# Linear attention in a three-stage kernel: the next chunk's projections laid between the heads of this one

**Profile.** The page is one execution under the profiler, slowest core; times in us unless marked ns, Lnnn a source line. Parts: engine busy times, 40 slices in busy tenths (PEclk is TensorE's granted clock), DMA queues, the critical chain, the costliest instruction groups (busy, mean ns, idle before and its releaser), DMA issues.

```text
span 2480.0 us, 34886 instructions
## 1 busy us (share of the span) xinstructions
PE 2357.7 (95%) x13326; PEld 1936.0 (78%) x13344; DVE 1661.3 (67%) x2662; ACT 1104.0 (45%) x1683; POOL 52.7 (2%) x29
## 2 busy tenths in 40 slices
PE   5999869998976999999999999999999999999999
PEld 3676668887865888888888888888888888777777
DVE  6666577788756756566657586666576666857764
ACT  3333343333326454454544454445454545445452
POOL 0000010011000000000000000000000000000000
PEclk8999979999986999999999999999999999999999
DMA  9776320000012211121111111111111111111211
GB/s 371 280 284 262 139 73 10 10 18 10 10 39 79 68 52 64 56 64 51 60 43 64 43 60 47 58 49 52 51 56 44 54 61 52 43 47 52 82 38 43
DMA packets 49249, 188.38 MB, mean 76 GB/s; under 512 B 7248, under 2 KB 7504, under 8 KB 45008
## 3 DMA queue, kind: packets, MB, share of 16 engines
q1 hardware_dynamic: 49104, 186.36, 21.3%
HBM read 177.95 MB, written 8.39 MB: 75 GB/s over the span
## 4 chain that ended last, share of the span: by engine, by line
PE 65%; DVE 3%; ACT 1%; issue 1%; DMA 0%; SPq 0%; ACTq 0%; DVEq 0%
PE ff_ps_down L83 11%; PE ff_ps_down L85 11%; PE ff_ps_down L84 11%; PE ff_ps_up L83 10%; PE ff_ps_up L85 10%; PE ff_ps_up L84 10%; PE ff_ps_lead L1284 1%; DVE ff_stats L1631 0%; PE ff_ps_lead L1276 0%; PE ff_ps_up L1304 0%; ACT ff_h_raw L1459 0%; DVE r_lo L1703 0%; DMA ff_stage<-x_scratch 0%; DVE x_res L1774 0%; PE ff_ps_up L1284 0%
## 5 line engine op out<-in xcount | busy, mean ns | idle before, releaser
L83 PE MATMUL ff_ps_up<-r_hi,ff_up_hi 128*128 128x512 f32 x1120 | 450.4, 402 | 13.2 <-ACT ff_stage L1500 12.3
L85 PE MATMUL ff_ps_up<-r_hi,ff_up_lo 128*128 128x512 f32 x1120 | 438.7, 392 | 0.0
L84 PE MATMUL ff_ps_up<-r_lo,ff_up_hi 128*128 128x512 f32 x1120 | 438.2, 391 | 0.0
L83 PE MATMUL ff_ps_down<-ff_down_hi,ff_hid_hi 128*128 128x512 f32 x864 | 339.9, 393 | 0.0
L85 PE MATMUL ff_ps_down<-ff_down_hi,ff_hid_lo 128*128 128x512 f32 x864 | 336.6, 390 | 0.0
L84 PE MATMUL ff_ps_down<-ff_down_lo,ff_hid_hi 128*128 128x512 f32 x864 | 336.2, 389 | 0.0
L1779 DVE SCALAR_TENSOR_TENSOR x_res<-ff_ps_down,ff_share,x_res 128x512 f32<-128x512 f32 x256 | 191.7, 749 | 187.1 <-PE ff_ps_down L85 184.4
L1760 DVE TENSOR_TENSOR ff_hid_lo<-ff_stage,ff_hid_hi 128x512 fp32r<-128x512 f32 x320 | 220.7, 690 | 138.3 <-ACT ff_stage L1520 136.0
L83 PEld LDWEIGHTS ff_ps_up<-r_hi,ff_up_hi 128*128 128x128 f32 x1120 | 212.2, 190 | 58.5 <-issue 11.6
L85 PEld LDWEIGHTS ff_ps_up<-r_hi,ff_up_lo 128*128 128x128 f32 x1120 | 211.5, 189 | 44.9
L84 PEld LDWEIGHTS ff_ps_up<-r_lo,ff_up_hi 128*128 128x128 f32 x1120 | 211.9, 189 | 42.6
(11 more groups left out here) (272 smaller groups left out, 4257.0 us busy)
## 6 DMA issues: line engine op xcount, KB each, us to landing
passing<-up_w SPq DMA_DIRECT2D x80, 512.0 KB, 3.4
passing<-down_w SPq DMA_DIRECT2D x80, 512.0 KB, 3.4
xa_ctxT<-ctxT SPq DMA_DIRECT2D x16, 2056.0 KB, 8.2
passing<-ctxN SPq DMA_DIRECT2D x8, 2048.0 KB, 13.4
xa_ctxN<-ctxN SPq DMA_DIRECT2D x8, 2048.0 KB, 13.1
passing<-attn_w SPq DMA_DIRECT2D x6, 1024.0 KB, 5.1
x_res<-x SPq DMA_DIRECT2D x4, 1024.0 KB, 11.4
xa_ctxR<-ctxR SPq DMA_DIRECT2D x64, 64.0 KB, 11.3
```

The source lines that it names most:

```text
L83: pe.matmul(out, w_hi, m_hi, start=first, stop=False, skip_group_check=resumed)
L84: pe.matmul(out, w_hi, m_lo, start=False, stop=False, skip_group_check=resumed)
L85: return pe.matmul(out, w_lo, m_hi, start=False, stop=last, skip_group_check=resumed)
```

**Starting point.**

- median time: 2482.67 us
- the profiled execution, its own time: 2482.31 us
- its span: 2480.0 us
- TensorE busy over the span: 2357.7 us (95%)
- VectorE / ScalarE / GpSimd busy: 1661.3 / 1104.0 / 52.7 us
- linear attention's first and last VectorE write of the chunk buffer `xc`: 327.1 us, 679.0 us
- start of the feed-forward's first VectorE operation: 745.68 us

**Computes.**

```python
y = xp[:, 0:Tv]*w_dw[:, 0] + xp[:, 1:Tv+1]*w_dw[:, 1] + xp[:, 2:Tv+2]*w_dw[:, 2]
x = x + einsum('btd,ed->bte', y, w_pw)
q, k, v = split(einsum('btd,ed->bte', x, w_qkv))        # 16 heads of 32
q, k = _apply_rope(q, sin, cos), _apply_rope(k, sin, cos)
q_phi, k_phi = elu(q) + 1, elu(k) + 1
num = einsum('bthd,bthdm->bthm', q_phi, cumsum(k_phi[..., None] * v[..., None, :], axis=1))
denom = sum(q_phi * cumsum(k_phi, axis=1), -1)
attn = einsum('btd,ed->bte', (num / (denom + 1e-6)).reshape(Bv, Tv, d), w_o)
delta = x - concatenate([x[:, :1], x[:, :-1]], axis=1)
x = x + sigmoid(einsum('btd,ed->bte', delta, w_gate) + b_gate) * attn
```

**Change tried.** The loop now goes over `i` from -1 to 7. Each round does the scores, heads, normalisation and output of chunk `i` and the projections of chunk `n = i + 1`, and ends with the pointwise projection of chunk `i + 2`. The query projection is cut in four parts, one behind every second head step, and the key projection in four, with the spreading of the reciprocals behind the first. `xc` has three buffers, the numerator goes to `exq` and not to `q`, the split of the convolution goes to `side_hi`/`side_lo`, and the spread reciprocals go to `ps_a`. The gate weight is staged before the value weight. The cosine product is in place (`times_cos`), no longer into `gate`. Both phis are made by one VectorE operation on 128 partitions each, and four ScalarE copies put the query's into `heads`.

```diff
-        xc = [fr.sbuf(f"xc{i}", [P, DC, CHUNK]) for i in range(2)]
+        xc = [fr.sbuf(f"xc{i}", [P, DC, CHUNK]) for i in range(3)]
...
+        # GpSimd, per chunk n
+                pool.wait_ge(s["rope_step"], 4 * n + 1)
+                times_cos(nc.gpsimd, q, slice(1, DC)).then_inc(s["cos_done"], 1)
+                pool.wait_ge(s["rope_step"], 4 * n + 3)
+                times_cos(nc.gpsimd, k, slice(1, DC)).then_inc(s["cos_done"], 1)
...
+        # TensorE
+            for i in range(-1, CHUNKS):
+                after = i + 1 < CHUNKS
+                if i >= 0:
+                    score(i)
+                    for n in range(STEPS):
+                        head(i, n)
+                        if after and n % 2:
+                            query_part(i + 1, n // 2)
...
+                if after:
+                    key_part(i + 1, 0)
+                if i >= 0:
+                    spread_reciprocals(i)
+                if after:
+                    for e in range(1, DC):
+                        key_part(i + 1, e)
+                if i + 2 < CHUNKS:
+                    transpose_norm(i + 2)
+                if i >= 0:
+                    output(i)
+                if after:
+                    gates(i + 1)
+                if i >= 0:
+                    x2_transposed(i)
+                if after:
+                    values(i + 1)
+                if i + 2 < CHUNKS:
+                    pointwise(i + 2)
...
+        # ScalarE, end of a round
+                    act.wait_ge(s["phi_sum"], n + 1)
...
+                    for j in range(HEADS_PER_CHUNK):
+                        to, phi = head_rows(j)
+                        a = act.activation(to, phi, copy)
+                    a.then_inc(s["phi_q"], 1)
...
+        # VectorE
+            def phi_q(n):
+                dve.wait_ge(s["exq_step"], 2 * n + 2)
+                dve.scalar_tensor_tensor(q[:], q[:], 0.0, exq[:], ALU.max, ALU.add).then_inc(s["phi_sum"], 1)
...
+            for i in range(-1, CHUNKS):
+                n, first, after = i + 1, i < 0, i + 1 < CHUNKS
+                if after:
+                    residual(n)
...
+                    mask(i, 0)
+                    mask(i, 1)
+                    if after:
+                        xc_low(n)
+                    for m in range(2, STEPS):
+                        mask(i, m)
+                    if i + 2 < CHUNKS:
+                        norm(i + 2)
+                    reciprocals(i)
+                    delta(i)
+                    normalised(i)
+                if after:
+                    shuffled(n, q, 0)
                 if not first:
+                    attention_lo(i)
+                if after:
+                    rotated(n, q, 0)
+                    if first:
+                        weight_lo(WV)
+                    shuffled(n, k, 1)
+                    rotated(n, k, 1)
+                    if first:
+                        weight_lo(WO)
                 if not first:
+                    mix(i)
+                if after:
+                    phi_q(n)
+                    phi_k(n)
+                if i + 2 < CHUNKS:
+                    taps(i + 2)
+                    conv_lo(i + 2)
+                if not first:
+                    x2_rows(i)
```

More of the change, by code:

```diff
@@ L560, in linear_attention @@
         x, ident = keep["x"], keep["ident"]
-        PW, WQ, WK, WV, WG, WO = range(6)
+        PW, WQ, WK, WG, WV, WO = range(6)
         late_hi = fr.sbuf("late_hi", [P, 2 * DC, D], F32R)
@@ L622, in linear_attention @@
         SMALL = 7
-        def chunks(step):
-            for i in range(CHUNKS):
-                step(i, i % 2, i == 0, i == CHUNKS - 1)
         def by_seq(buf, c):
@@ L683, in _, with transpose_norm @@
             pool.wait_ge(s["small_in"], 16 * SMALL)
[L685 to L692, removed]
+            for n in range(CHUNKS):
+                pool.wait_ge(s["rope_step"], 4 * n + 1)
+                times_cos(nc.gpsimd, q, slice(1, DC)).then_inc(s["cos_done"], 1)
+                pool.wait_ge(s["rope_step"], 4 * n + 3)
+                times_cos(nc.gpsimd, k, slice(1, DC)).then_inc(s["cos_done"], 1)
+                if n == 0:
                     pool.wait_ge(s["stage_lo"], 6)
                     nc.gpsimd.memset(heads, 0.0).then_inc(s["heads_zero"], 1)
[L696 to L705, removed]
         @block.tensor
         def _(pe):
-            def transpose_norm(i):
-                pe.wait_ge(s["xn_done"], i + 1)
+            def transpose_norm(n):
+                pe.wait_ge(s["xn_done"], n + 1)
+                if n >= 2:
+                    pe.wait_ge(s["norm_done"], n - 1)
+                elif n:
+                    pe.wait_ge(s["xT_done"], n)
                 for c in range(DC):
@@ L714, in transpose_norm, with weight_split, project_part @@
                 last.then_inc(s["xnT_ps"], 1)
-            def project_part(n, ps, m_hi, m_lo, e):
-                w_hi, w_lo = weight(n)
+            def weight_split(w, n):
+                if n == 0:
+                    pe.wait_ge(s["stage_lo"], w + 1)
+            def project_part(w, ps, m_hi, m_lo, e):
+                w_hi, w_lo = weight(w)
                 cols = slice(e * P, (e + 1) * P)
@@ L723, in project_part, with project @@
                 return last
-            def project(n, ps, m_hi, m_lo, done):
+            def project(w, ps, m_hi, m_lo, done):
                 for e in range(DC):
-                    last = project_part(n, ps, m_hi, m_lo, e)
+                    last = project_part(w, ps, m_hi, m_lo, e)
                 last.then_inc(done, 1)
[L730 to L776, removed]
@@ new lines, in pointwise, with query_part @@
+            def pointwise(n):
+                weight_split(PW, n)
+                pe.wait_ge(s["y_lo_done"], n + 1)
+                if n:
+                    pe.wait_ge(s["gate_x_done"], n)
+                project(PW, ps_b, side_hi, side_lo, s["pw_ps"])
+            def query_part(n, e):
+                if e == 0:
+                    weight_split(WQ, n)
+                    pe.wait_ge(s["xc_lo_done"], n + 1)
+                mm = project_part(WQ, ps_b, main_hi, main_lo, e)
+                if e == DC - 1:
+                    mm.then_inc(s["q_ps"], 1)
@@ L778, in step, with key_part, score @@
+            def key_part(n, e):
+                if e == 0:
+                    weight_split(WK, n)
+                mm = project_part(WK, ps_c, main_hi, main_lo, e)
+                if e == DC - 1:
+                    mm.then_inc(s["k_ps"], 1)
+            def score(i):
                 pe.wait_ge(s["phi_q"], i + 1)
-                pe.wait_ge(s["phi_k"], 2 * i + 2)
+                pe.wait_ge(s["phi_k"], i + 1)
                 for t in range(CT):
@@ L786, in step @@
                     mm.then_inc(s["scores_ps"], 1)
-                pe.wait_ge(s["v_done"], i + 1)
-                for n in range(STEPS):
-                    t, c = n // DC, n % DC
-                    toks = slice(t * P, (t + 1) * P)
[L793 to L808, removed]
@@ L809, in step @@
-                if last:
-                    spread_reciprocals(i)
[L811 to L824, removed]
+            def head(i, n):
+                t, c = n // DC, n % DC
+                toks = slice(t * P, (t + 1) * P)
+                if n == 0:
+                    pe.wait_ge(s["v_done"], i + 1)
+                    if i:
+                        pe.wait_ge(s["x2_done"], i)
+                    else:
+                        pe.wait_ge(s["xT_done"], 2)
+                pe.wait_ge(s["masked"], STEPS * i + n + 1)
+                for j in range(HEADS_PER_CHUNK):
+                    h = HEADS_PER_CHUNK * c + j
+                    rows = slice(j * HEAD, (j + 1) * HEAD)
+                    pe.matmul(wide(ps_d)[rows, c, toks], v[:, t, h * HEAD:(h + 1) * HEAD], scores[n % 2][:, j, :],
+                              start=True, stop=True)
+                for j in range(HEADS_PER_CHUNK):
+                    rows = slice(j * HEAD, (j + 1) * HEAD)
+                    mm = pe.matmul(ps_a[rows, 0, toks], ones_strip[:, DC - 1 - c:DC - 1 - c + HEAD], scores[n % 2][:, j, :],
+                                   start=c == 0, stop=c == DC - 1)
+                mm.then_inc(s["heads_ps"], 1)
@@ new lines, in spread_reciprocals, with output, gates @@
+            def spread_reciprocals(i):
+                pe.wait_ge(s["rec_done"], i + 1)
+                for c in range(DC):
+                    mm = pe.matmul(wide(ps_a)[:, c, :], spread[:, c, :], den, start=True, stop=True)
+                mm.then_inc(s["spread_ps"], 1)
+            def output(i):
+                weight_split(WO, i)
+                pe.wait_ge(s["a_lo_done"], i + 1)
+                project(WO, ps_d, side_hi, side_lo, s["wo_ps"])
+            def gates(n):
+                weight_split(WG, n)
+                pe.wait_ge(s["q_raw"], n + 1)
+                project(WG, ps_b, main_hi, main_lo, s["gate_ps"])
@@ new lines, in values @@
```

(248 more changed lines are left out.)

142 lines of the change are left out of this document (42 added, 100 removed).

**Outcome.** Run time stayed within half a per cent, down by 0.49%.

The changed kernel takes 2471.68 us (median of six, 2470.95 to 2474.05), the kernel before 2482.85 us in the same comparison. The ratio is 0.9951, with a 95% interval of 0.994 to 0.9961: faster by 0.49%, about 12 us, where 31 us were forecast. The profiled execution spans 2470.0 us, against 2480.0.

A forecast was written before the change was run, and what follows sets the result against it. TensorE was taken to bound each round; 5.6 us of holes filled less 1.2 given back is 4.4 a round, six rounds 26 us, plus about 5, about 31 us in all: 2452 us, range 2443 to 2466.

The forecast's parts named there:

- TensorE sets the pace, and its holes are what can be had: Steady round of 49.6 us: TensorE, busy 45.9, is the limit; filling its waits gives 5.6 us per round.
- the wait for the phis (2.0 us): TensorE's 2.04 us wait before the scores goes, as the phis are ready before the round begins.
- that for the masks (2.8): Eight head steps take 6.8 us, their matmuls an estimated 4.0; query projection quarters fill the 2.8 us between.
- that for the split attention (0.8): TensorE's 0.8 us wait before the output projection goes, as the normalisation runs under the key projection.
- A round of 45.2 us, 4.4 less: Steady round falls from 49.6 us: 5.6 us of holes filled, 1.2 us given back.
- about as long (27 us) as TensorE's work beside it: VectorE's serial chain from the last mask to the convolution's low part, 27 us, about matches TensorE's work alongside.
- 1.2 us given back: Per steady round, lost to the first query part waiting for the next chunk's residual and split, and small later waits.
- Six rounds give 26 us: Six full rounds, each 4.4 us shorter, save 26 us in the kernel.
- The first projections gain and lose about nothing: Kernel start: chunk 1's pointwise projection waits behind two more weight splits, but its scores no longer wait; net about zero.
- the round without a pointwise projection gives 5 us: Beyond the six full rounds, the round lacking a pointwise projection saves about 5 us more.
- The feed-forwards were taken as unchanged: The prediction called the tail unchanged and gave it no gain or loss.
- The strongest way to the other side: VectorE's serial chain sets the round; TensorE waits 6 us more, round 51 us, kernel 2491 us; chance of slower 0.03.

**Why the prediction named the right gain and missed its size.**

The main cause of the outcome: the change shortens a steady round of TensorE from 49.2 us on average to 46.9, six times, mainly by filling the holes in which it waited for phis and masks, and it could have been 45.2. Making VectorE alone do the cosine product gave 45.24 us a round and 2457.94 us for the kernel. A smaller part of the gain is the clock: of the six rounds before, four took 48.7 to 49.1 us at a granted clock of 1.00 and two took 50.0 and 50.1 at 0.97, with TensorE busy for 46.3 us instead of 45.0. All six rounds after have 1.00. That is 2.6 of the 14.0 us that the six rounds gained.

- **TensorE sets the pace, and its holes are what can be had: right, with one hole too large.** It forecast that the wait for the phis (2.0 us), that for the masks (2.8) and that for the split attention (0.8) would go. They did: no wait for phis or for the attention's low part is left, and eight head steps take 4.1 us. But the 2.8 us for the masks came from a round at the lower clock (6.8 us less 4.0). In the four rounds at full clock the eight steps took 5.7 to 6.1 us before, so the masks held 1.7 to 2.0 us there. With the query projection put back in one piece behind the heads the kernel took 2479.6 us, 8 us above the changed kernel.
- **A round of 45.2 us, 4.4 less: the step that failed.** It took VectorE's chain from the last mask to the convolution's low part to be "about as long (27 us) as TensorE's work beside it", with 1.2 us given back for all waits and no term for GpSimd's product running beside it. The chain measured 30.8 us (435.15 to 465.96), and 29.2 with the whole cosine on VectorE. Two of its operations per round had grown. In place, the cosine product must follow the shuffle, so GpSimd's share no longer runs beside the one-input shuffle but beside two-input products of VectorE, which grew from 1.23 to 2.87 us and from 0.41 to 2.08. From the start of the attention's low part to the end of the second rotation the chain took 11.7 us, against 10.1 with the whole cosine on VectorE, and TensorE waited 1.25 us before every pointwise projection. Without GpSimd's product the wait was gone and a round took 45.24 us. That is 10 of the 20 us missed. No run put the product back into a buffer of its own, with GpSimd's share beside the shuffle, so what that would give stays open. That 45.24 meets the 45.2 forecast is partly luck: the start of 49.6 us and the 1.2 us given back were too high (the one wait left there is 0.5 us), the 2.8 us for the masks took off too much, and these errors cancel.
- **Six rounds give 26 us.** Besides, all six were counted at 49.6 us before, the mean of three rounds of which two were the slow ones. The six averaged 49.2; this is 2 us more.
- **"The first projections gain and lose about nothing", and the round without a pointwise projection gives 5 us: missed by 6 us.** The first and last stretches together became 1.2 us longer (123.2 to 124.4). In the first round the pointwise projection of chunk 1 stood behind the output weight's split and both phis on VectorE, and TensorE idled 13.1 us. Putting that convolution ahead of the phis and the weight's high part earlier cut the idle to 6.8 us and the kernel to 2465.5 us (a ratio to the kernel before of 0.9921, for 0.9951). The prediction named the two weight splits in front of it and did not price them.
- **The feed-forwards were taken as unchanged.** They took 2.5 us more (1734.3 to 1736.8), with the same program. The granted clock in 5 us of their opening was 0.68 where before it had 0.95, as these two busy-time rows show (before, then after, each from 10 us after the feed-forward's first VectorE operation; the granted clock is the third value from the end). Other runs of this study lay between 1733.5 and 1735.0, so no cause in the change is claimed.

```profile
755.70:760.70 5.00, 4.72 (x41) 4.34 (x39) 2.40 (x5) 4.97 (x13) 0.00 (x0) 0.95 0.37 105
```

```profile
743.20:748.20 5.00, 4.84 (x32) 4.44 (x30) 2.66 (x5) 4.97 (x14) 0.00 (x0) 0.68 0.33 113
```

- **The strongest way to the other side, VectorE's chain becoming the round's length: the right mechanism, reached in part.** With the padded phi on VectorE again the wait reached 5 us, the round 52.8 us, and the kernel 2513.5 us, longer than the forecast's 51 us a round, as the granted clock fell too (0.93 to 0.97). ScalarE's four copies (4.2 us on an engine that is busy 21.8 of 46.9 us) are what kept the change from being slower.

With the first round's order and the cosine edit together the kernel took 2451.8 us, next to the 2452 forecast. In its trace the first round is 6.9 us shorter than in the changed kernel's and the six rounds 10.0, so 17 of the 20 us missed were in these two places. The last stretch gave 2.1 more, and the feed-forwards, which neither edit touches, 3.3.

**What to carry to other kernels.**

When work is overlapped, price the helper engines' serial chain anew: not the durations of before, but each operation with what will then run beside it. An operation made "in place" gains a dependency, and that moves it in time; look at which neighbour it moves onto. And when a loop is turned round, draw the first round by itself, since one-time work such as weight splits stands there in front of what the next round needs first. Before a duration is taken from one round as a term of a sum, look at the granted clock of that round and at its neighbours.

**What the runs showed of the hardware.**

VectorE operations with two inputs in on-chip memory and GpSimd's product exclude each other whole; neither is merely slowed. In the last full chunk, VectorE came first three times in a row and GpSimd's product took 4.20 us, not 2.7. VectorE's three operations, then GpSimd's one:

```profile
678.50 1.24 DVE L960 TENSOR_TENSOR la_side_lo<-la_exq,la_side_hi 128x1024 fp32r<-128x1024 f32 x1
679.62 1.25 DVE L1013 TENSOR_TENSOR la_swap<-la_swap,la_sin 128x1024 f32<-128x1024 f32 x1
680.76 0.45 DVE L639 TENSOR_TENSOR la_q<-la_q,la_cos 128x256 f32<-128x256 f32 x1
```

```profile
678.73 4.20 POOL L639 TENSOR_TENSOR la_q<-la_q,la_cos 128x768 f32<-128x768 f32 x1 [36.96 <-DVE la_swap L1008]
```

From the end of the last (681.21) to GpSimd's end (682.93) are 1.72 us, and in a steady round, where VectorE came first only once, from the end of `side_lo` (445.25) to GpSimd's end (446.94) are 1.69: GpSimd's own work, for which one side or the other waits wherever they overlap. Before the change nearly all of it lay beside the shuffle of one input, which was not stretched (1.35 us), and only its end met the two-input product behind it (1.48 us, not 1.23). GpSimd's line, then VectorE's:

```profile
446.24 2.10 POOL L640 TENSOR_TENSOR la_gate<-la_q,la_cos 128x768 f32<-128x768 f32 x1 [31.94 <-ACT la_q L891]
```

```profile
446.20 0.43 DVE L640 TENSOR_TENSOR la_gate<-la_q,la_cos 128x256 f32<-128x256 f32 x1 [5.20 <-ACT la_q L891]
...
446.55 1.35 DVE L974 STREAM_SHUFFLE la_swap<-la_q 128x1024 f32<-128x1024 f32 x1
447.94 1.48 DVE L976 TENSOR_TENSOR la_swap<-la_swap,la_sin 128x1024 f32<-128x1024 f32 x1
```

The padded phi of before shows the same once more. It overlapped GpSimd's sum for the key's phi, and one of its four operations took 2.22 us where the others took 1.21. With the padded phi on VectorE again in the changed kernel, and no such sum beside it, the four took 4.90 us, not 5.90:

```profile
461.18 1.84 POOL L703 TENSOR_TENSOR la_k<-la_k,la_swap 128x512 f32<-128x512 f32 x1 [5.23 <-ACT la_k L902]
```

```profile
461.89 2.22 DVE L647 SCALAR_TENSOR_TENSOR passing<-la_q,la_exq 32x1024 f32<-32x1024 f32 x1
```

The Trainium skill, page "SBUF — State Buffer", section "SBUF: two separate sides", says that VectorE and GpSimd share a pair of ports as an exclusive lock, taken for a whole instruction by whichever starts first, and on VectorE's side by operations with two inputs in that memory. This case's traces agree: the 1.7 us of GpSimd's product show up whole, once in GpSimd's 4.20 us behind three VectorE operations and once in VectorE's 2.87 us for 1.23.
